# Cross attention and an expert feed-forward block: each batch's front one slot earlier, 36 candidate sums per head, five of sixteen low parts by TensorE

### Which function is being tuned?

```python
def ffn(x, w_q, keys, expert_down, expert_up, norm_w):
    xn = rmsnorm(x, norm_w)
    q = (xn @ w_q.T).reshape(b, t, H, 2, DK)
    sim1 = einsum('bthd,hkd->bthk', q[..., 0, :], keys[:, :, 0, :])
    sim2 = einsum('bthd,hkd->bthk', q[..., 1, :], keys[:, :, 1, :])
    s1, i1 = top_k(sim1, 8)
    s2, i2 = top_k(sim2, 8)
    all_idx = (i1[..., :, None] * 64 + i2[..., None, :]).reshape(b, t, H, 64)
    all_sc = (s1[..., :, None] + s2[..., None, :]).reshape(b, t, H, 64)
    fs, pk = top_k(all_sc, 8)
    fi = take_along_axis(all_idx, pk, axis=-1)
    hidden = gelu(einsum('btd,bthkd->bthk', xn, expert_down[fi]), approximate=False)
    hidden = hidden * relu(fs)
    return einsum('bthk,bthkd->btd', hidden, expert_up[fi])

x = x + attention(layernorm(x), ctx, ctx, w_q, w_k, w_v, causal)
x = x + ffn(layernorm(x), ...)
```

### Which lines change?

The numbers of the slots of a batch's front go down by one; what stood in slot 0 (the turned context and the turned normed x) goes to slot 15 of the preceding pass. The one-hots of the second group go from slot 8 to slot 7. A low part is made by TensorE and ScalarE in slots 6, 11, 12, 13 and 14 and by VectorE in the other eleven, instead of in every other slot. The best 8 of the sums are searched among 36 per head: all 8 of the first rank, and the first 4 of each other rank; the ranks are found back by four operations instead of two. The normalised x is made by ScalarE from a scale and an offset, which VectorE makes by one small operation, instead of by two operations of VectorE.

```diff
+    NSUM = K + (K - 1) * K // 2
...
-    DOWN_AT = {8: (0, 2), 11: (2, 4), 13: (4, 8)}
-    HOT_AT = (6, 8, 9, 10, 11, 12, 13, 14)
+    DOWN_AT = {7: (0, 2), 10: (2, 4), 12: (4, 8)}
+    HOT_AT = (6, 7, 9, 10, 11, 12, 13, 14)
     HBUF = 3
     LOW_LAG = 2
+    LOW_LEFT = (6, 11, 12, 13, 14)
...
-        sums = work.bitcast(F32).rearrange("p (t h a) -> p t h a", t=NT, h=NHEAD)
+        sums = work.bitcast(F32)[:, 0 : NT * NHEAD * NSUM].rearrange("p (t h a) -> p t h a", t=NT, h=NHEAD)
 
...
         key2_low, key2_high = rank[:, 0], rank[:, 1]
...
+        def low_left(n):
+
+            return (n + LOW_LAG) % NPAIR in LOW_LEFT
+
+        def lows(n, left):
+
+            whole, rest = (n + LOW_LAG + 1) // NPAIR, (n + LOW_LAG + 1) % NPAIR
+            made = whole * len(LOW_LEFT) + sum(1 for k in LOW_LEFT if k < rest)
+            return made if left else n + 1 - made
...
+            def turned_in(b):
+                act.wait_ge(front_filled, b * FILLS + 1)
+                copy(flat(ctx_t[:]), f_ps[0][:])
+                act.wait_ge(front_filled, b * FILLS + 2)
+                copy(flat(normed_t[:]), f_ps[1][:])
+
+            def x_normalise(b):
+                act.wait_ge(x_root_ready, b + 1)
+                act.wait_ge(x_loaded[b % 2], 16 * (b // 2 + 1))
+                after(act, front_filled, (b - 1) * FILLS + 8)
+                for t in range(NT):
+                    nc.scalar.activation(normed[:, t, :], x_in[:, b % 2, t, :], ACT.Identity, bias=offset[:, t : t + 1],
+                                         scale=rstd[:, NT + t : NT + t + 1]).then_inc(normed_ready, 1)
...
             def low_part(n):
 
-                act.wait_ge(low_made, n // 2 + 1)
+                act.wait_ge(low_made, lows(n, True))
...
-                    if lagged(stages, k, LOW_LAG) and n % 2 == 0:
+                    if lagged(stages, k, LOW_LAG) and k in LOW_LEFT:
                         low_part(n - LOW_LAG)
-                    if "front" in stages and k == (9 if it else 7):
+                    if "front" in stages and k == (8 if it else 6):
                         act.wait_ge(front_filled, it * FILLS + 8)
                         after(act, h_filled, (it - 2) * NPAIR)
                         copy(flat(z16[:, it % 3, 0]), f_ps[1][:], scale=Z_SCALE)
...
+                    if "following" in stages and k == 9:
+                        x_normalise(it + 1)
...
                         if k == 0:
-                            filled(0)
-                            copy(flat(ctx_t[:]), f_ps[0][:])
-                            filled(1)
-                            copy(flat(normed_t[:]), f_ps[1][:])
-                        if k == 1:
                             filled(2)
                             copy(flat(q_t[:]), f_ps[1][:])
-                        if k == 3:
...
-                        if k == 4:
+                        if k == 3:
                             filled(5)
...
-                        if 10 <= k < 14:
-                            i = k - 10
+                        if 9 <= k < 13:
+                            i = k - 9
                             filled(8 + i)
...
+                    if "following" in stages and k == SLOTS - 1:
+                        turned_in(it + 1)
...
+            x_normalise(0)
+            turned_in(0)
             passes(act, body)
...
+            def x_offset(steps):
+
+                steps.link(nc.vector.scalar_tensor_tensor(offset[:], mean_var[:, NT:, 0], -1.0, rstd[:, NT:],
+                                                          ALU.mult, ALU.mult))
+                dve.sem_inc(x_root_ready, 1)
...
-                pairs = [P, NT * NHEAD, K, K]
                 side = lambda s: top[:, s].rearrange("p t h k -> p (t h) k")
+                every = sums.rearrange("p t h a -> p (t h) a")
+                pick.add(nc.vector.tensor_tensor(
+                    every[:, :, 0:K], side(0)[:, :, 0:1].to_broadcast([P, NT * NHEAD, K]), side(1), ALU.add))
+                pairs = [P, NT * NHEAD, K - 1, K // 2]
                 pick.link(nc.vector.tensor_tensor(
-                    sums.rearrange("p t h (a b) -> p (t h) a b", a=K), side(0).unsqueeze(3).to_broadcast(pairs),
-                    side(1).unsqueeze(2).to_broadcast(pairs), ALU.add))
+                    every[:, :, K:].rearrange("p g (a b) -> p g a b", b=K // 2),
+                    side(0)[:, :, 1:].unsqueeze(3).to_broadcast(pairs),
+                    side(1)[:, :, 0 : K // 2].unsqueeze(2).to_broadcast(pairs), ALU.add))
...
                 at = best_at.rearrange("p t h k -> p (t h k)")
-                pick.add(ts(rank[:, 0], at, 3, None, ALU.logical_shift_right))
-                pick.add(ts(rank[:, 1], at, K - 1, None, ALU.bitwise_and))
+                row, rows = quarter[:, 0], quarter[:, 1]
+                pick.link(ts(row, at, 2, None, ALU.logical_shift_right))
+                pick.add(ts(rank[:, 0], row, -1.0, 0.0, ALU.add, ALU.max))
+                pick.link(nc.vector.scalar_tensor_tensor(rows, row, 2.0, row, ALU.is_ge, ALU.mult))
+                pick.add(nc.vector.scalar_tensor_tensor(rank[:, 1], rows, -4.0, at, ALU.mult, ALU.add))
                 pick.met()
...
-                    if lagged(stages, k, LOW_LAG) and k % 2:
-                        low_part((it - 2) * NPAIR + k - LOW_LAG)
-                    if lagged(stages, k, 1):
-                        times_weight(it, k)
                     if "tail" in stages and k == 3:
 
                         dve.wait_ge(up_done, (it - 2) * NPAIR)
@@ -859,6 +893,10 @@
                                 o, acc[t], token_scale[:, it % 3, t : t + 1], o, ALU.mult, ALU.add))
                         fin.met()
                         dve.sem_inc(out_ready, 1)
+                    if lagged(stages, k, LOW_LAG) and k not in LOW_LEFT:
+                        low_part((it - 2) * NPAIR + k - LOW_LAG)
+                    if lagged(stages, k, 1):
+                        times_weight(it, k)
...
-                    if "front" in stages and k == 2:
+                    if "front" in stages and k == 1:
 
                         dve.wait_ge(front_filled, b * FILLS + 4)
...
-                        if k == 6:
+                        if k == 5:
 
...
-                        if k == 7:
+                        if k == 6:
                             front.met()
                             spread(0, front, 1.0 + 1e-6, 1e-11)
                             if "following" in stages:
                                 spread(NT, front, 1.0, 1e-5)
                             inverse_root(slice(0, 2 * NT if "following" in stages else NT), front)
                             normalise(0, lambda t: x1[:, it % 3, t, :], z_ready)
-                        if it == 0 and k == 7:
+                            if "following" in stages:
+                                x_offset(front)
+                        if it == 0 and k == 6:
                             keys()
                     if "pick" in stages and k in HOT_AT:
...
-                        if k == 9:
+                        if k == 8:
...
-                    if "following" in stages and k == 10:
-                        x_normalise(it + 1)
...
-                        if k in (12, 13):
-                            search(0, k == 13, b)
-                        if k in (14, 15):
-                            search(1, k == 15, b)
...
-                pe.wait_ge(w_lo_odd if n % 2 else w_lo_even, n // 2 + 1)
+                pe.wait_ge(w_lo_left if low_left(n) else w_lo_taken, lows(n, low_left(n)))
...
-                    if lagged(stages, k, LOW_LAG) and n % 2 == 0:
+                    if lagged(stages, k, LOW_LAG) and k in LOW_LEFT:
...
-                        front(it, k)
+                        front(it, k + 1)
                         if it == 0:
...
+                    if "following" in stages and k == SLOTS - 1:
+                        front(it + 1, 0)
...
-                    if "front" in stages and k == 8:
+                    if "front" in stages and k == 7:
                         pe.wait_ge(z_ready, NT * (it + 1))
                         turn_tiles(f_ps[1], normed)
```

More of the change, by code:

```diff
@@ L76, in cross_attention_and_expert_ffn @@
     EXPONENT = 0x7F800000
-    C_SEARCH, C_PICK, C_HOT, C_FINAL = 64, 53, 16, 2
+    C_SEARCH, C_PICK, C_HOT, C_FINAL = 64, 56, 16, 2
     es = ExitStack()
@@ L123, in cross_attention_and_expert_ffn @@
         newton = sb("newton", [P, 2 * NT])
+        offset = sb("offset", [P, NT])
         neg_max = sb("neg_max", [P, NT])
@@ L153, in cross_attention_and_expert_ffn @@
         rank = numbers[:, 128:384].rearrange("p (s n) -> p s n", s=2)
+        quarter = hit[:, 0].bitcast(U16).rearrange("p (s n) -> p s n", s=2)
         key2_low, key2_high = rank[:, 0], rank[:, 1]
@@ L233, in cross_attention_and_expert_ffn @@
         front_filled = sem("front_filled")
+        x_root_ready = sem("x_root_ready")
         normed_ready = sem("normed_ready")
@@ L259, in cross_attention_and_expert_ffn @@
```

(57 more changed lines are left out.)

### Where does the old version spend its time?

The page is one execution under the profiler, slowest core; times in us unless marked ns, Lnnn a source line. Parts: engine busy times, 40 slices in busy tenths (PEclk is TensorE's granted clock), DMA queues, the critical chain, the costliest instruction groups (busy, mean ns, idle before and its releaser), DMA issues.

```text
span 1159.6 us, 38461 instructions
## 1 busy us (share of the span) xinstructions
PE 1110.6 (96%) x15946; PEld 909.5 (78%) x15946; DVE 1036.9 (89%) x3977; ACT 735.6 (63%) x1273; POOL 22.2 (2%) x25
## 2 busy tenths in 40 slices
PE   4789799999999999999999999999999999998998
PEld 3655578878888887878888887878888887876887
DVE  2697999999999999999999999999999999999833
ACT  1367666676666666576666666666666666664654
POOL 6000000000000000000000000000000000000000
PEclk7899899999999999999999999999999999999999
DMA  9300000100000000000000010000000000000000
GB/s 328 130 1 20 11 11 3 28 3 27 4 20 12 3 29 3 29 3 20 12 20 12 2 29 3 28 3 21 11 18 14 3 20 3 10 3 10 3 11 10
DMA packets 18462, 26.96 MB, mean 23 GB/s; under 512 B 1008, under 2 KB 17264, under 8 KB 17264
## 3 DMA queue, kind: packets, MB, share of 16 engines
q1 hardware_dynamic: 18288, 24.51, 6.5%
HBM read 20.32 MB, written 4.19 MB: 21 GB/s over the span
## 4 chain that ended last, share of the span: by engine, by line
PE 85%; DVE 10%; ACT 3%; issue 2%; DMA 0%; SPq 0%; DVEq 0%; ACTq 0%
PE bank L1065 27%; PE bank L1046 18%; PE bank L1048 9%; PE bank L1099 8%; PE bank L1188 7%; PE bank L1145 2%; PE bank L1160 2%; PE bank L1071 2%; PE bank L1172 2%; PE bank L1152 2%; PE bank L1126 2%; DVE top_at L716 2%; DVE hot_a L810 1%; PE bank L999 1%; DVE bank L831 1%
## 5 line engine op out<-in xcount | busy, mean ns | idle before, releaser
L1065 PE MATMUL bank<-z,down_t 128*128 128x256 f16 x3072 | 379.8, 274 | 1.5 <-DVE w_lo L839 0.9
L1046 PE MATMUL bank<-up,w_hi 128*128 128x256 f16 x2048 | 350.1, 273 | 6.1 <-DVEq L861 5.3
L1065 PEld LDWEIGHTS bank<-z,down_t 128*128 128x128 f16 x3072 | 296.0, 98 | 53.4 <-ACT w_lo L449 4.2
L458 ACT ACTIVATE bank<-bank,gelu_scale 128x512 f32<-128x512 f32 x256 | 169.5, 662 | 197.2 <-PE bank L1065 189.6
L1048 PE MATMUL bank<-up,w_lo 128*128 128x256 f16 x1024 | 279.7, 273 | 0.0
L1046 PEld LDWEIGHTS bank<-up,w_hi 128*128 128x128 f16 x2048 | 199.1, 98 | 48.2 <-issue 11.5
L495 ACT ACTIVATE s_all<-bank,s_scale 128x512 f32<-128x512 f32 x256 | 161.8, 684 | 86.1 <-PE bank L1099 86.1
L831 DVE TENSOR_TENSOR bank<-bank,s_all 128x512 f32<-128x512 f32 x256 | 177.3, 692 | 13.0 <-ACT bank L458 6.7
L442 ACT ACTIVATE w_hi<-bank 128x512 f16<-128x512 f32 x256 | 153.2, 598 | 49.4 <-DVE bank L831 49.3
L810 DVE TENSOR_TENSOR hot_a<-codes_t,col 128x2048 f16<-128x2048 f16 x128 | 155.2, 1212 | 2.1 <-PE bank L1099 1.6
L1099 PEld LDWEIGHTS bank<-hot_b,hot_a 64*128 64x128 f16 x8192 | 111.0, 93 | 33.2 <-issue 28.2
(11 more groups left out here) (134 smaller groups left out, 1083.9 us busy)
## 6 DMA issues: line engine op xcount, KB each, us to landing
x_in<-in_x SPq DMA_DIRECT2D x16, 256.0 KB, 2.8
q_t<-in_ctx SPq DMA_DIRECT2D x16, 256.0 KB, 3.0
s_all<-in_L_ffn_expert_down SPq DMA_DIRECT2D x4, 1024.0 KB, 11.6
s_all<-in_L_ffn_expert_up SPq DMA_DIRECT2D x4, 1024.0 KB, 13.4
out_dram<-x SPq DMA_DIRECT2D x16, 256.0 KB, 2.2
up<-in_L_ffn_w_q SPq DMA_DIRECT2D x1, 2048.0 KB, 12.7
up<-in_L_ffn_keys SPq DMA_DIRECT2D x2, 256.0 KB, 13.4
up<-in_L_xattn_w_q SPq DMA_DIRECT2D x1, 256.0 KB, 2.7
```

Of the source, the lines that this page charges most:

```text
L458: nc.scalar.activation(tile, tile, ACT.Gelu, scale=gelu_scale[:, 0:1]).then_inc(gelu_ready, 1)
L1046: mm(acc[t], w_hi[:, (n - UP_LAG) % WBUF, e, cols], up[:, 2 * j + e, part, :], start=(j == 0 and e == 0 and t == 0 and part == 0), stop=Fa ...
L1065: h = mm(h_ps[n % HBUF][:, e * NTOK : (e + 1) * NTOK], down_t[:, gp, a, j * P : (j + 1) * P], z16[:, (it + 1) % 3, zp, a, :], start=(e == ...
```

### What were the times without the change?

| | before |
|---|---|
| time, median of 3 runs | 1160.08 us (1158.53 to 1161.35) |
| the profiled execution | 1161.45 us, its span 1159.6 us |
| TensorE busy (page, part 1) | 1110.6 us, 96% |
| VectorE busy | 1036.9 us, 89% |
| ScalarE busy | 735.6 us, 63% |
| chain that ended last, by engine | PE 85%, DVE 10%, ACT 3%, issue 2% |
| of it TensorE's subtraction, L1071 | 2.1%, 128 matmuls |
| granted TensorE clock, mean | 0.985 |

### What was predicted before the run?

VectorE, no longer TensorE, was to set the pass: +0.3 us 14 times, +4 us, offset by 0.6 us in each of the last two passes, some 2 us early and better spreading: 0 to +1, so 1159.5 us (8 in 10: 1151 to 1167).

### Did it help?

New time over old: 1.0701, so slower.

The changed kernel takes 1241.36 us (median of 4 runs, 1240.3 to 1242.71), the kernel before 1159.44 us beside it: a ratio of 1.0701, 95% interval 1.0688 to 1.0713. It is slower by 82 us. The profiled execution has a span of 1239.6 us, TensorE busy 1128.0 us (91%), VectorE 1053.5 us (85%), ScalarE 724.5 us (58%), and a mean granted clock of 0.961 instead of 0.985.

What follows compares the result with a forecast made beforehand.

Steps and rivals of the forecast that it cites:

- both engines are full in the steady passes: Passes between first and last: TensorE busy 65.42 of 65.5 us, VectorE 62.86, waiting 0.35 us a pass for another engine.
- a net of 0.65: VectorE's load a pass: +2.6 us of added work less 1.95 us saved, giving 65.7 us instead of about 65.1.
- the new places spread VectorE's work better: Low parts left to TensorE where VectorE searches; claimed to win back part of the +4 us.
- some 2 us won in the first two passes: First two passes, VectorE long on the chain without low parts: shorter sums and earlier front save some 2 us.
- TensorE loses three subtractions: TensorE's work each pass: 0.19 us per subtraction, 0.6 us a pass, so it could run one in about 64.9 us.
- the shorter searches: VectorE's searches through 36 instead of 64 values: about 0.03 of 0.21 us saved each, 32 times, 0.9 us.
- the fewer sums: VectorE gives up 448 of 1024 sums a pass, claimed to save about 0.4 us.
- The strongest way to the other side: Small operations overlap, searches shrink more, TensorE still sets the pace: 1149 us; chance of faster 0.37.

### Why was the prediction wrong?

**The outcome and its main cause.** The change made the kernel slower by 82 us (1241.4 us against 1159.4). The cause is the place of the front (a batch's norm, attention, second norm and similarities): moved one slot earlier alone, in an otherwise unchanged kernel, it gave 1244.7 us; the changed kernel with only the front and the second one-hots back in their slots took 1166.7 us. TensorE, which had waited for nobody in the steady passes, now waits 4.7 us in each, and for a stretch behind the longest wait works at the lower clock, some 1.5 us more. Over the whole span its idle time grew from 49.0 to 111.6 us.

**Where the front's place costs.** All three engines go through their slots in order, so what one needs of another must be ready slot by slot, not on the average of the pass. A pass has 16 slots; a low part is the low f16 half of a slot's weighted values, and TensorE fills a slot only when the low part of three slots before is made.
- Slots 7 and 8, the larger part. From the end of TensorE's slot 2 VectorE works 19.8 us without waiting for another engine (final products, picks, the front's sum and norm, first one-hots, and the low parts between) until it has made the low part that TensorE's slot 8 needs; TensorE has 15.9 us of work in that time. It waits 1.30 us for the normalised x and 2.52 us for the low part, and slot 8 then runs at the 1.2 GHz level (granted clock 0.50 at its lowest, 0.57 over 4 us). Before the change the same run took VectorE 14.9 us, against 17.3 us of TensorE's work, and the front's normalisation stood behind that low part. With only the first two groups of one-hots moved a slot later, out of that run, the kernel took 1204.7 us: the wait in slot 8 fell to 0.33 us, the clock stayed up, 37 us came back.
- The pass's start. The turned x of the next batch is copied by ScalarE at the end of slot 15, behind a high part that waits for VectorE's searches, and TensorE's slot 0 needs it at once: 0.68 us a pass, and 1.80 us once the other wait had been cut. With the turning and the copies alone moved ahead the kernel took 1232.3 us, 9 us less; with the later one-hots as well, 1179.1 us. So relief at these two ends brought back 62 of the 82 us. Most of what is left, 17.2 us, stands as TensorE's wait for the normalised x in slot 7; that it would all come back wasn't tried.
- Slot 2. The exponentials, with a table load, now stand ahead of the high part that VectorE's slot 3 needs. The changed kernel hides this behind the final products; with those put back behind the low part it took 1253.4 us, and with the high part ahead of the exponentials as well 1222.0 us. The Trainium skill, ScalarE: Activation LUTs, section What ACT_TABLE_LOAD costs, gives about 1283 ns for such a load, and about 2.66 us for the switch with a drain. The trace of the changed kernel agrees on the load, 1283 ns in all 14, and not on the switch: the exponential began 1.32 us after the gelu had ended (647.08 us against 645.76).

**The steps of the prediction.**
- That both engines are full in the steady passes, and VectorE waits only 0.35 us a pass for another engine: right for the kernel before. In it lay the fault: from two full engines it was concluded that only their loads a pass count. That step failed. VectorE's busy time grew by 1.2 us a pass (62.76 to 63.94; a net of 0.65 had been reckoned), a fifth of the 6 us that the pass grew by; TensorE's waits for VectorE and ScalarE, 4.7 us a pass, and the slower stretch behind them make the rest.
- That the new places spread VectorE's work better and win back a part: the opposite of what happened, and the step that decided. The front alone cost 84 us; the prediction counted its earlier place, together with the shorter sums, as some 2 us won in the first two passes, and no wait in the others. For the low parts no run shows a gain by their places: with them back in the even slots the changed kernel took 1254.3 us, 13 us more, but its TensorE is 12.1 us longer busy and only 2.4 us longer idle.
- That TensorE loses three subtractions, 0.6 us a pass: right, 0.22 us each in the trace. With the front early it came through, as that last run shows (10.5 us in all). With the front in its old place it bought nothing: that kernel has this saving too and is 6 us slower than before, as TensorE waits 11.0 us for low parts and 9.1 us for the picks.
- That the shorter searches save 0.03 us each and the fewer sums 0.4 us: right (191 ns for 219, 181 for 211; 0.62 and 0.28 us for the two sums, in part overlapping, for 1.22). They lie in slots 0 and 1 of the changed kernel, where VectorE then waits 1.48 us for ScalarE's high part and, ahead of slot 3, 0.72 us for TensorE, so they shorten nothing there.
- The strongest way to the other side was said to be a faster kernel at 1149 us, and the forecast was 1159.5 us. No case in it had a chain that hands over from engine to engine inside a pass, and the range ended at 1167.
- VectorE's queue is strictly in order, says the Trainium skill, PSUM — Partial Sum Buffer, section Engine vs sequencer instructions. The trace of the changed kernel agrees: the normalised x that TensorE turns in slot 7, wanted from 663.6 us on, stands in VectorE's list behind the final products and the picks' keys and codes, none of which it needs, and comes 1.30 us late.

### What carries over to other kernels?

Where several engines each go through a list slot by slot, two engines full on the average say that nothing can be moved freely, not that only the sums count. Before moving a stage by a slot, add up for each pair of engines what the one has to do between the thing it waits for and the thing that the other waits for, and compare it with the other's work in between: here 14.9 us against 17.3 before the move and 19.8 against 15.9 after it, and nearly every duration in these sums stood in the timelines of the kernel before. One pair isn't enough: for the front moved alone this sum at slot 8 gave a forecast of 1195 us, and 1244.7 were measured, as TensorE also waited at the accumulator in slot 3 and at the pass's start. And ask what a copy at a pass's end stands behind.

### What was not expected of the hardware?

TensorE's waits can cost more than their length. In the changed kernel 1.30 and 2.52 us, with 0.7 us of work between them, were followed by a granted clock of 0.57 over 4 us (0.50 at its lowest), some 1.5 us a pass. In the kernel with the later one-hots 1.28 and 0.33 us left it at 1.00 there, and its mean over the run at 0.986, against 0.961. In the kernel with nothing but the front moved, a wait of 2.14 us with no other close ahead of it left it at 1.00 as well. Whether the closeness or the length of the second wait decides, no run separates.
